# Splitting the last stage's weights inside the feed-forward's tiles, keeping them in DRAM, and reordering the hand-over

### What is the reference?

```python
x = x + tanh(g_xattn[0]) * L0_attention(layernorm(x), ctx, Wq, Wk, Wv, Wo)     # 16 heads, 4 key/value heads
x = x + tanh(g_ffn[0])   * (bf16(layernorm(x)) @ dequantized_fp4(W).T)          # 1024 x 1024
y = layernorm(x)                                                                # L1 attention, one head of 1024
attn = softmax(((y @ Wq.T + bq) @ (ctx @ Wk.T + bk).T) / 32)
x = x + tanh(g_xattn[1]) * (attn @ ctx)
y = layernorm(x)                                                                # L1 feed-forward with a chosen rank
x = x + tanh(g_ffn[1])   * (y @ W.T + b + lora(y, rank=argmax(softmax(y @ gate_w.T + gate_b))))
```

### What was edited?

- In slots 1 to 12 of stage c, SyncE loads one of 12 pieces a slot (three of batch 0's natural context, eight of the last weight, one of the rank weight), ScalarE and VectorE split it at the end of the slot, and the two f16 parts are stored to a DRAM scratch. After tile 13's output projection `load_pieces` brings all of it back in split form, with no splitting left there.
- TensorE keeps three of tile 12's eight fold columns (from `HELD = 5` on) for slot 14, where they stand between tile 13's other steps; tile 13's own fold is interleaved with batch 0's scores, probabilities and attention.
- The transposed contexts of batches 0 and 1 are loaded and split earlier, both in slot 13.
- The natural context has two buffers in place of one: batch 1's is loaded and split already in slot 14.

```diff
+    last_s = nc.dram_tensor("last_scratch", [P, 2, PIECES, D], F16).ap()
...
-            staged = kept("d_staged", [P, 3, D], F32)
+            cn_raw_1 = kept("d_cn_raw1", [P, 3, D], F32)
+            piece_in = cn_raw_1[:, 0, :]
+            piece_p = cn_raw_1[:, 1, :].bitcast(F16).rearrange("p (l c) -> p l c", l=2)
...
+            def load_piece(sp, u):
...
+                elif c is None:
+                    sp.dma_start(piece_in, w1[:, bass.ds(u - 3, 1), :].rearrange("p k c -> p (k c)")
+                                 ).then_inc(piece_loaded, 16)
...
+            def store_piece(sp, u):
...
+                sp.wait_ge(piece_lo, u + 1)
+                sp.dma_start(last_s[0:m, :, bass.ds(u, 1), :].rearrange("p l k c -> p l (k c)"), piece_p[0:m, :, :]
+                             ).then_inc(piece_stored, 16)
+            def piece_high(act, u):
+                m, scale = (P, WS) if context_chunk(u) is None else (CH[context_chunk(u)][1], 1.0)
+                act.wait_ge(piece_loaded, 16 * (u + (2 if isinstance(u, int) and u == PIECES - 1 else 1)))
+                wait(act, piece_stored, 16 * u)
+                act.activation(piece_p[0:m, 0, :], piece_in[0:m, :], ACT.Copy, scale=scale).then_inc(piece_hi, 1)
...
+                m, scale = (P, WS) if context_chunk(u) is None else (CH[context_chunk(u)][1], 1.0)
+                dve.wait_ge(piece_hi, u + 1)
+                dve.scalar_tensor_tensor(out=piece_p[0:m, 1, :], in0=piece_in[0:m, :], scalar=scale, in1=piece_p[0:m, 0, :],
+                                         op0=ALU.mult, op1=ALU.subtract).then_inc(piece_lo, 1)
+            def load_pieces(sp):
+                sp.wait_ge(wo_done, 2 * TILES)
+                sp.wait_ge(piece_stored, 16 * PIECES)
+                for part in range(2):
+                    sp.dma_start(cn[:, part, 0:2, :], last_s[:, part, 0:2, :]).then_inc(cn_first, 16)
+                    sp.dma_start(cn[0:CH[2][1], part, 2, :], last_s[0:CH[2][1], part, 2, :]).then_inc(cn_first, 16)
+                load_natural(sp, 1, 1)
+                sp.dma_start(wo_early[:, 0, :, :], last_s[:, 0, 3:3 + KD, :]).then_inc(w_hi_in, 16)
+                sp.dma_start(wb_p[:, :, :], last_s[:, :, PIECES - 1, :]).then_inc(wb_in, 16)
+                sp.dma_start(wo_early[:, 1, :, :], last_s[:, 1, 3:3 + KD, :]).then_inc(w_lo_in, 16)
...
+                            store_piece(sp, t - 3)
+                        load_piece(sp, t - 2)
+                        if isinstance(t, int) and t == 3:
+                            sp.dma_start(ag_in[:, :, :], wag).then_inc(wag_loaded, 16)
                         sp.wait_ge(x2_ready, 2 * (t - 1))
                         load_x(sp, p, t)
...
+                        if inside(s, TILES) and inside(s + 1, TILES) and not (isinstance(s, int) and s == 0):
+                            load(j + p, 1 - p, s + 1)
                         if isinstance(s, int) and s == TILES - 1:
                             sp.wait_ge(wo_done, 2 * s)
                             load_raw(sp, B, 0)
-                            for c in range(3):
...
-                            for part in range(2):
-                                sp.dma_start(rowsT[0][:, part, :, :], t_s[part, :, :, 0:Q]).then_inc(tx_loaded[0], 16)
+                            store_piece(sp, PIECES - 1)
+                            sp.wait_ge(t_stored, 64)
+                            for i in range(2):
+                                for part in range(2):
+                                    sp.dma_start(rowsT[i][:, part, :, :], t_s[part, :, :, rows(i, Q)]
+                                                 ).then_inc(tx_loaded[i], 16)
...
                             load_raw(sp, B + 1, 1)
...
                         if inside(s - 1, TILES):
                             store_rows(1 - p, s - 1)
                         if isinstance(s, int) and s == TILES - 1:
-                            for k in range(3):
-                                load_staged(sp, "w", k)
+                            load_pieces(sp)
                         if isinstance(s, int) and s == TILES:
...
-                        if isinstance(s, int) and s == SLOTS - 1:
                             load_second(sp)
+                        if isinstance(s, int) and s >= TILES:
                             store_turned(sp, s - 2)
...
                     def slot(j, p, s):
+                        if isinstance(s, int) and s == TILES - 1:
+                            for k in range(KD):
+                                split_low(pool, 0, B, k)
                         if inside(s - 2, TILES) and not (isinstance(s, int) and s == TILES):
                             turned_low(s)
...
                         if isinstance(s, int) and s == TILES - 1:
+                            pool.wait_ge(y1_ready, TILES)
                             for k in range(KD):
-                                split_low(pool, 0, B, k)
+                                split_low(pool, 1, B + 1, k)
                         if isinstance(s, int) and s == TILES:
                             turned_low(s)
                             prob_trailing(pool, 0)
-                            for k in range(KD):
-                                split_low(pool, 1, B + 1, k)
                             norm3_root(pool, Q, 0)
+                            pool.wait_ge(y3_ready, 1)
+                            natural_low(pool, 1, 1)
...
+                        if isinstance(s, int) and s == TILES - 1:
+                            for k in range(KD):
+                                split_high(act, 0, B, k)
                         if inside(s - 1, TILES):
                             act.wait_ge(y1tr, s)
...
-                        if isinstance(s, int) and s == TILES - 1:
-                            for k in range(KD):
-                                split_high(act, 0, B, k)
-                            act.wait_ge(wo_done, 2 * TILES)
...
+                        if inside(s - 1, PIECES):
+                            piece_high(act, s - 1)
...
+                        if isinstance(s, int) and s == TILES - 1:
+                            act.wait_ge(wo_done, 2 * TILES)
                             for k in range(KD):
                                 split_high(act, 1, B + 1, k)
-                            for k in range(3, 5):
-                                staged_high(act, "w", k)
+                        if isinstance(s, int) and s == TILES:
+                            turned_high(s)
+                            exponent(act, 0)
                             probs_read(act, 0)
-                            staged_high(act, "w", 5)
-                            act.wait_ge(wb_loaded, 32)
-                            act.activation(wb_p[:, 0, :], b_in[:, :], ACT.Copy, scale=WS).then_inc(wb_hi, 1)
-                            for k in range(6, KD):
-                                staged_high(act, "w", k)
+                            natural_high(act, 1, 1, 1)
...
                         if isinstance(s, int) and s == TILES:
-                            softmax_head(dve, 0, 0, 0)
+                            folded(s - 1, 1)
...
                             dve.tensor_tensor(y2T[:, 1, :], tr32, y2T[:, 0, :], ALU.subtract).then_inc(y2T_lo, 1)
+                        if isinstance(s, int) and s == TILES:
+                            softmax_head(dve, 0, 0, 0)
...
-                            for c in range(3):
-                                first_natural_low(dve, c)
+                        if isinstance(s, int) and s == TILES:
+                            softmax_tail(dve, 0)
+                        if inside(s - 1, TILES):
+                            wait(dve, tT_lo, s - 1)
+                            folded(s, 0)
+                            if isinstance(s, int) and s == TILES:
+                                attention_added(dve, 0, 0)
+                            if not (isinstance(s, int) and s == TILES - 1):
+                                folded(s, 1)
+                        if inside(s - 1, PIECES):
+                            piece_low(dve, s - 1)
+                        if isinstance(s, int) and s == 2:
...
-                                weight_low(dve, k)
...
+                    def fold(s, chunks):
...
+                        for m in chunks:
+                            h = m // (KD // 2)
+                            if m % (KD // 2) == 0:
...
+                                    pe.wait_ge(y2T_lo, s)
+                                for k in range(KD):
+                                    last = mm(t_ps[:, h, m * P - h * HALF:(m + 1) * P - h * HALF],
+                                              Mt[:, b, k, m * P:(m + 1) * P], y2T[:, a, k * P:(k + 1) * P],
+                                              start=(n == 0 and k == 0), stop=(n == 2 and k == KD - 1))
+                            if m % (KD // 2) == KD // 2 - 1:
+                                last.then_inc(t_done, 1)
...
```

(155 more changed lines are left out.)

75 lines of the change are left out of this document (12 added, 63 removed).

### Where does the old version spend its time?

The page is one execution under the profiler, slowest core; times in us unless marked ns, Lnnn a source line. Parts: engine busy times, 40 slices in busy tenths (PEclk is TensorE's granted clock), DMA queues, the critical chain, the costliest instruction groups (busy, mean ns, idle before and its releaser), DMA issues.

```text
span 2032.1 us, 37336 instructions
## 1 busy us (share of the span) xinstructions
PE 1964.3 (97%) x13968; PEld 1297.8 (64%) x13968; DVE 1044.1 (51%) x2002; ACT 741.7 (36%) x1559; POOL 729.1 (36%) x719
## 2 busy tenths in 40 slices
PE   7999999999999999999999989999999967999998
PEld 3478888885666666666665545666766745666665
DVE  5545555534555555545555654343343555555564
ACT  4411111222555555555555651111111233444442
POOL 0000000111565656555665550011010235667662
PEclk9999999999999999999999999999999988999999
DMA  6533333333222222333222453231322565666661
GB/s 209 144 99 110 100 108 103 116 102 80 65 69 66 68 64 65 77 100 72 68 64 64 121 136 103 63 94 57 83 80 59 150 198 169 200 212 203 192 213 60
DMA packets 313217, 223.86 MB, mean 110 GB/s; under 512 B 247984, under 2 KB 284848, under 8 KB 308896
## 3 DMA queue, kind: packets, MB, share of 16 engines
q1 hardware_dynamic: 286000, 209.92, 36.0%
q10 hardware_dynamic: 27120, 12.60, 2.3%
HBM read 170.76 MB, written 51.65 MB: 109 GB/s over the span
## 4 chain that ended last, share of the span: by engine, by line
PE 85%; DVE 4%; ACT 2%; DMA 2%; issue 1%; SPq 0%; POOL 0%; DVEq 0%; ACTq 0%
PE a_pr L668 12%; PE c_x_ps L1527 9%; PE b_kv_ps L1067 9%; PE b_kv_ps L1071 9%; PE d_f_ps L1947 8%; PE b_s_ps L1108 7%; PE c_t_ps L1584 7%; PE b_o_ps L1123 7%; PE d_a_ps L1734 3%; PE b_mx_ps L1083 3%; PE a_pr L664 2%; PE c_f_ps L1557 2%; PE d_s_ps L1705 2%; DVE d_y3T L1903 1%; DVE c_y2T L1476 1%
## 5 line engine op out<-in xcount | busy, mean ns | idle before, releaser
L870 POOL TENSOR_TENSOR b_probT<-b_exp,b_probT 128x448 f16<-128x448 f32 (+2 forms) x256 | 265.0, 1038 | 296.8 <-ACT b_probT L934 296.7
L448 POOL TENSOR_TENSOR cT<-ctx_raw,cT 128x375 f16<-128x375 f32 x256 | 228.2, 911 | 126.1 <-ACT cT L443 126.1
L668 PE MATMUL a_pr<-a_yT,proj_q_p 128*128 128x256 f16 x2016 | 223.2, 273 | 0.0
L668 PEld LDWEIGHTS a_pr<-a_yT,proj_q_p 128*128 128x128 f16 x2016 | 197.2, 98 | 23.5
L1071 PE MATMUL b_kv_ps<-wkv_p,cT 128*128 128x384 f16 (+1 forms) x1152 | 210.7, 326 | 0.0
L1004 DVE TENSOR_REDUCE b_nmax<-b_mx_ps 112x2 f16<-112x974 f32 x128 | 149.6, 1169 | 109.6 <-PE b_mx_ps L1083 109.5
L1067 PE MATMUL b_kv_ps<-cT,wkv_p 128*128 128x375 f16 x1152 | 199.2, 323 | 0.0
L1108 PE MATMUL b_s_ps<-b_qT,b_kT 96*128 96x448 f16 (+5 forms) x768 | 190.4, 356 | 3.2 <-DMA b_qT<-b_nrow 2.2
L1123 PE MATMUL b_o_ps<-b_probT,b_v 128*128 128x448 f16 (+5 forms) x768 | 187.3, 352 | 4.4 <-POOL b_probT L870 4.4
L932 ACT ACTIVATE b_exp<-b_s_ps 128x448 f32<-128x448 f32 (+2 forms) x256 | 137.7, 538 | 128.5 <-PE b_s_ps L1108 121.9
L1947 PE MATMUL d_f_ps<-wo_early,d_y3T 128*112 128x512 f16 x768 | 174.6, 381 | 0.0
(11 more groups left out here) (200 smaller groups left out, 2814.2 us busy)
## 6 DMA issues: line engine op xcount, KB each, us to landing
ctx_raw<-in_ctx_t SPq DMA_DIRECT2D x32, 1500.0 KB, 8.0
d_cn_raw<-in_ctx_nat SPq DMA_DIRECT2D x30, 512.0 KB
b_qT<-qk_scratch SPq DMA_DIRECT2D x32, 336.0 KB, 4.4
o_scratch<-b_o SPq DMA_DIRECT2D x128, 84.0 KB, 1.9
qk_scratch<-a_heads SPq DMA_DIRECT2D x70, 144.0 KB, 2.1
x_scratch<-c_x SPq DMA_DIRECT2D x14, 512.5 KB, 3.6
raw<-in_x SPq DMA_DIRECT2D x14, 512.0 KB, 4.0
wkv_p<-in_x SPq DMA_DIRECT2D x14, 512.0 KB, 3.3
```

The source lines that it names most:

```text
L448: pool.tensor_tensor(cT[:, p, 1, k, 0:S], ctx_raw[:, k, :], cT[:, p, 0, k, 0:S], ALU.subtract).then_inc(split_lo, 1)
L668: last = mm(pr[:, n % PR, 0:GT * P], w[:, b, k, at * P:(at + 1) * P], yT[:, g % 2, a, k, :], start=(x == 0 and k == 0), stop=(x == 2 and k ...
L870: pool.tensor_tensor(pT[0:m, c, 1, :], ex[0:m, i % 2, :], pT[0:m, c, 0, :], ALU.subtract).then_inc(p_lo, 1)
```

### What were the times without the change?

| | before |
|---|---|
| time, median of 3 | 2032.49 us (2031.14 to 2034.63) |
| the profiled execution's own time | 2033.91 us |
| its span in the trace | 2032.1 us |
| TensorE (PE) matmul busy | 1964.3 us, 97% of the span |
| VectorE (DVE) busy | 1044.1 us, 51% |
| ScalarE (ACT) busy | 741.7 us, 36% |
| GpSimd (POOL) busy | 729.1 us, 36% |
| mean granted TensorE clock | 0.99 of full speed |
| chain that ended last | PE 85%, DVE 4%, ACT 2%, DMA 2% |

### Did it help?

The edit saved 1.4% of the run time.

The kernel after takes 2004.42 us (2003.76 to 2004.54) against 2032.70 us for the kernel before with one more run: 28.3 us less, a ratio of 0.9861 (95% interval 0.9846 to 0.9875). Its span in the trace is 2002.0 us, 30.1 us less.

The account below looks back on a forecast made before the run. TensorE was taken to bound the stages on both sides. Removing 22.3 + 4.1 + 3.4 = about 30 us, with a few more, less 5 us returning, gave about 30 us net: 2002.5 us, range 1995 to 2012.

Parts of the forecast that it names:

- The 22.3 us wait at batch 0's gate: Hand-over: TensorE waits 22.27 us as ScalarE puts batch 1's late-loaded natural context before batch 0's turned rows; 22.3 us removed.
- The 4.1 us for tile 13's norm: Hand-over: TensorE waits 4.11 us for tile 13's second norm, behind VectorE's weight splits; removed by their departure and held columns.
- The clock term of 3.4 us: After the wait for tile 13's norm: granted clock 0.86 over 24 us, about 3.4 us lost, counted as removed.
- a few more: Further gain, beyond about 30 us removed, in short waits and in the clock after the long wait; not in the sum.
- The splits inside twelve steady tiles: Each tile adds one split of about 1 us on ScalarE and VectorE and about 1 MB of DMA; taken as free.
- The way to no gain: Twelve tiles: the piece's loads and splits delay TensorE 2.6 us each, 31 us are spent, time about 2033 us.
- 5 us back at batch 2: Batch 2: GpSimd splits, context load and more splits take some 27 us against 21.6 us of TensorE work; 5 us return.

### Why was the prediction right?

The forecast was 2002.5 us, about 30 us less, within 1995 to 2012; measured were 2004.42 us, 28.3 us less by the times and 30.1 us by the spans. The main cause of the gain is that TensorE no longer stands idle where the feed-forward tiles hand over to the last stage: from tile 13's first transposes to batch 3 its waits in the trace add up to 30.8 us before (22.27 + 4.11 + 1.28 + 1.12 + 1.12 + 0.65 + 0.21) and to 4.8 us after (2.07 + 1.16 + 0.65 + 0.31 + 0.21 + 0.20 + 0.19), 26.0 us less. The largest of them, 22.27 us before batch 0's gate, is gone. The stretch itself, from those transposes to batch 3's scores, is 29.7 us shorter; the other 3.7 us is matmuls that ran slower behind those waits.

**The 22.3 us wait at batch 0's gate: right, and with the cause that was named.** The prediction blamed ScalarE's order: batch 1's natural context, loaded late, was copied ahead of batch 0's turned rows (the transposed normed rows that the gate reads). ScalarE in the kernel before shows the last weight split, the context and the turned rows; in the kernel after the context is copied while TensorE still works on the last tile:

```profile
1664.05 1.06 ACT L1235 ACTIVATE wo_early<-d_staged 128x1024 f16<-128x1024 f32 x1 [8.53 <-DMA d_staged<-in_w]
...
1681.19 2.95 ACT L1824 ACTIVATE wkv_p<-d_cn_raw 128x1024 f16<-128x1024 f32 x3 [15.13 <-DMA d_cn_raw<-in_ctx_nat]
1684.05 0.90 ACT L1829 ACTIVATE d_y3T<-d_tr 128x896 f16<-128x896 f32 x1
```

```profile
1645.21 2.95 ACT L1788 ACTIVATE wkv_p<-d_cn_raw 128x1024 f16<-128x1024 f32 x3 [4.33 <-PE d_a_ps L1757]
...
1652.49 0.92 ACT L1850 ACTIVATE d_y3T<-d_tr 128x896 f16<-128x896 f32 x1 [1.06 <-PE d_tr L1992]
```

With that context alone loaded and split early (in slot 14, while the last tile is folded) in the kernel before, the wait shrank to 5.18 us and the stretch by 15.4 us. With it put back to its late place in the kernel after, 15.89 us of wait returned, although no weight was split there any more. The prediction took the whole 22.3 us as one term. It has two parts, about 5 to 6 us and 16 to 17 us by these two kernels: the last weight split, which itself waited 8.53 us for its load, set when the last tile's copy and store could start, and the late load, which took 9.59 us to land, hung behind that store. The smaller part is therefore less the work of splitting than the ring: ScalarE stood idle for a load whose buffer a split on VectorE had freed only at about 1660.0 us.

**The 4.1 us for tile 13's norm and the clock behind it: right that both go, in part wrong on the cause, and the clock priced too high.** The prediction put this wait behind weight splits on VectorE, and gave its removal to their departure and to the held fold columns together. With no columns held, 2.23 us of this wait and 1.12 us of the one before the feed-forward came back, and the kernel took 2009.14 us, 4.7 us more. So the held columns filled those 2.23 us, and the rest went with the splits and the new order of the steps. The traces divide the rest, though no kernel changed one alone: with no columns held the transposes start 8.40 us after tile 13's feed-forward does, in place of 11.56 us. Of these 3.16 us, 1.44 us lie ahead of VectorE's last operation of the norm, where the splits on ScalarE and VectorE are gone. The other 1.72 us lie in that operation, 0.81 us in place of 2.53; before, GpSimd's split of tile 12 (2.12 us from 1635.79 us) ran beside it, and in the new order that split comes later. (1.27 us of the gain went to score matmuls that moved behind the transposes, so the wait itself fell by 1.88 us.) VectorE before and after:

```profile
1635.93 2.53 DVE L104 TENSOR_SCALAR c_y<-c_x,c_norm_mean_var,c_norm_rstd 128x1024 f32<-128x1024 f32 x1 [0.74 <-POOL c_norm_rstd L99]
```

```profile
1630.29 0.81 DVE L105 TENSOR_SCALAR c_y<-c_x,c_norm_mean_var,c_norm_rstd 128x1024 f32<-128x1024 f32 x1 [0.74 <-POOL c_norm_rstd L100]
```

The clock term of 3.4 us was 0.14 of 24 us, idle time included; the granted clock from 1636 to 1660 us did go from 0.86 to 1.00, but the matmuls there, the transposes and the fold behind them, got only about 2.1 us shorter. What the prediction called a few more and did not price made up for it: about 5.1 us, 3.5 us of short waits (1.28 + 1.12 + 1.12) and 1.6 us of slower matmuls behind the long wait.

**The splits inside twelve steady tiles cost nothing: right.** A steady tile keeps TensorE busy 31.21 of 31.40 us before and after, with VectorE at 13.10 us in place of 11.96, and tile 13's first transposes come at 1625.23 us before and, with the held columns counted, at 1624.99 us after. The way to no gain that the prediction named, 2.6 us more in each tile, is not there at all.

**5 us back at batch 2: right in size, partly by luck.** The prediction expected one wait, from a chain of GpSimd's splits, a load and more splits that lasts longer than TensorE's work. The trace shows 4.4 us: a wait of 2.07 us for GpSimd's split of batch 2's context, and a batch 2 of 23.96 us in place of 21.67. The chain was the one forecast, but 25.0 us long (last fold's end at about 1648.98 us to the split's end at 1674.02) in place of some 27, against 23.0 us that TensorE needed meanwhile, its shorter waits included; so it cost 2.07 us and not 5. The other 2.3 us were not in the forecast. The largest piece, 1.16 us, is the cause of the 22.3 us wait once more, in small: batch 2's natural context, queued behind the same store, is copied ahead of batch 1's turned rows, after ScalarE waited 6.12 us for it:

```profile
1676.22 2.95 ACT L1788 ACTIVATE wkv_p<-d_cn_raw 128x1024 f16<-128x1024 f32 x3 [6.12 <-DMA d_cn_raw<-in_ctx_nat]
```

With the last tile's split put ahead of batch 1's natural split, these waits went, but the stretch fell by 1.2 us only and the time was 2003.72 us: GpSimd's three operations of 2.13 us then ran against two VectorE operations on the way to batch 1's probabilities, which took 1.91 and 2.15 us in place of 0.41 and 0.36. The Trainium skill's page "SBUF — State Buffer", section "Who interferes with whom", says that a `cast` or `tensor_scalar` of VectorE can, if its operands allow it, take the ports that it shares with GpSimd, and that the second to issue then blocks until the first is done. The trace agrees: the two operations end at 1657.97 and 1660.15 us, GpSimd's, at 6.40 us for three from 1653.55 us, at about 1657.8 and 1659.95 us.

How the 29.7 us divide depends on what is counted first. The early context gives 15.4 us alone and 12.4 us as the last part. The splits in the tiles, with the new order of batch 0's steps and of the contexts, give 13.2 us alone. The held columns give 4.8 us, or 4.1 us with the context late. Apart from what the traces show at tile 13's norm, these kernels don't tell the splits, and the loads that went with them, from the new order of batch 0's steps; that stays open.

### What carries over to other kernels?

At a hand-over between stages, look at which load an engine's fixed order puts ahead of the operation that TensorE waits for: one load behind the last store cost about as much here, 12 to 15 us, as all the splits and the old order of the steps. Work that has to be done once can go into the tiles of a stage that one other engine bounds, if it is stored away in its final form; here twelve such splits were free. Before reordering GpSimd to free one wait, look at what VectorE does in the place to which its operations move.

### What did the runs show of the hardware?

- A wait of about 2 us does not always bring the clock down. Behind 2.07 us before batch 2 the granted clock stayed at 1.00 (1674 to 1698 us) and 16 score matmuls took 2.75 us. In the kernel with no columns held, behind 2.43 us at the same place, it was 0.69 (1678.5 to 1684 us) and they took 4.41 us. Waits of the same length differ too: behind 2.23 us for tile 13's norm the clock was 0.72 in that kernel (1634 to 1640 us, transposes 1.97 us) and 1.00 in the one that also had the context late (1635 to 1641 us, transposes 1.09 us). These are means over the two levels of 1.2 and 2.4 GHz; the transposes of 1.97 us against 1.04 us are nearly all at the lower one. The Trainium skill's page "TensorE: Matmul & The Clock Gate", section "What's actually happening", gives just these two levels; which waits bring on the lower one is not shown by these runs.
- GpSimd's hold on VectorE also meets very small operations: a `tensor_scalar` on 112x4 values, 0.23 us in the kernel before, took 1.86 us in the kernel after, while GpSimd split the last tile:

```profile
1655.78 1.86 DVE L1886 TENSOR_SCALAR d_gs<-d_gs,d_small 112x4 f32<-112x4 f32 x1
```

```profile
1655.48 2.13 POOL L1377 TENSOR_TENSOR c_tT<-c_t,c_tT 128x1024 f16<-128x1024 f32 x1
```
